# Attention scores: one head per 64-row tile instead of two heads over 98 rows with a zero half

### What is the reference?

```python
q = (x @ wq.T + bq).reshape(B, S, H, D).transpose(0, 2, 1, 3)   # B, S, H, D = 4, 1024, 16, 16
k = (x @ wk.T + bk).reshape(B, S, KV, D).transpose(0, 2, 1, 3)  # KV = 4
...
q = _apply_rope(q, cos, sin)
k = _apply_rope(k, cos, sin)
k = jnp.repeat(k, G, axis=1)                                    # G = 4
v = jnp.repeat(v, G, axis=1)
scores = jnp.einsum('bhqd,bhkd->bhqk', q, k)
scores = jnp.where(causal[None, None, :, :], -jnp.inf, scores)
attn = jax.nn.softmax(scores / sqrt(D), axis=-1)
out = jnp.einsum('bhqk,bhkd->bhqd', attn, v)
```

### What was edited?

Each head of a pair gets 64 partitions of its own (0 and 64 on), its stack on 48 of them and the row for the maxima behind it. The keys are kept once in each half, and there is no zero half, so nothing is cleared. Both kinds of score matmul read 48 or 49 rows from partition 0 or 64. The two heads of a pair always write to two banks, the mask is added to each bank by its own matmul, and the scores are issued two heads at a time, with one wait for both banks. Maximum units that were placed between the two heads of a pair come behind them. Buffers of the next phase that lay in the second half of the keys get a buffer of their own.

```diff
 PIECES = 3
 STACK = PIECES * D
-PAIR = 2 * STACK
-SHIFT = PAIR
-ROWS = PAIR + 2
+HALF = P // 2
+SHIFT = STACK
+ROWS = STACK + 1
...
-            "qs": sb("qs", [P, H // 2, S], F32R), "ks": sb("ks", [P, 2, KV, S], F32R),
+            "qs": sb("qs", [P, H // 2, S], F32R), "ks": sb("ks", [P, KV, S], F32R),
...
-        sp.dma_start(f32(kept["ks"][STACK * half:STACK * half + STACK, half, :, c * CW:c * CW + CW]),
+        sp.dma_start(f32(kept["ks"][HALF * half:HALF * half + STACK, :, c * CW:c * CW + CW]),
                      scratch["k"][c].rearrange("p (d g) s -> (p d) g s", g=KV)).then_inc(kept["qk_in"][c], 16)
...
-            sp.wait_ge(k_zero, 3)
             sp.wait_ge(shift_copied, 16)
-            sp.dma_start(f32(ks[SHIFT:SHIFT + 2, :, :, :]), scratch["shift"]).then_inc(kept["shift_in"], 16)
+            for half in range(2):
+                sp.dma_start(f32(ks[HALF * half + SHIFT:HALF * half + SHIFT + 1, :, :]), scratch["shift"])\
+                  .then_inc(kept["shift_in"], 16)
...
-            nc.gpsimd.memset(f32(ks[:, 0, :, :]), 0.0).then_inc(k_zero, 1)
...
-            nc.vector.memset(f32(ks[:, 1, 0:KV - 1, :]), 0.0).then_inc(k_zero, 1)
             statistics(0)
-            nc.vector.memset(f32(ks[:, 1, KV - 1, :]), 0.0).then_inc(k_zero, 1)
...
 def unit_scores(ps, bank, u):
 
-    width = u[3]
-    if 2 * width <= CW:
-        return ps[:, bank, 0:2 * width].rearrange("p (h k) -> p h k", h=2)
-    return ps[:, bank:bank + 2, 0:width]
+    return ps[:, bank:bank + 2, 0:u[3]]
...
-    one_bank = diagonal and 2 * width <= CW
     for half in range(2):
-        mm_ = nc.tensor.matmul(scores[:, half, :], qs[0:PAIR, 2 * g + pair, qt * P:qt * P + P],
-                               ks[0:PAIR, half, g, k0:k0 + width],
-                               start=not (one_bank and half), stop=not diagonal)
-        if diagonal and not one_bank:
+        rows = slice(HALF * half, HALF * half + STACK)
+        mm_ = nc.tensor.matmul(scores[:, half, :], qs[rows, 2 * g + pair, qt * P:qt * P + P],
+                               ks[rows, g, k0:k0 + width], start=True, stop=not diagonal)
+    if diagonal:
+        for half in range(2):
             mm_ = nc.tensor.matmul(scores[:, half, width - P:width], identb[:, :], future[:, :],
                                    start=False, stop=True)
-    if one_bank:
-        mm_ = nc.tensor.matmul(scores[:, :, width - P:width], identb[:, :],
-                               future[:, None, :].to_broadcast([P, 2, P]), start=False, stop=True)
...
-    return G * (groups_before(n) + rows_tile(n)) + G - 1
+    return G * (groups_before(n) + rows_tile(n)) + 2
...
-                        if G * k + i == rows_block(n) and n + 1 < NI:
+                        if G * k + i == rows_block(n) - 1 and n + 1 < NI:
                             shift_row(n + 1)
...
-                    for i in range(G):
-                        u = G * k + i
+                    for pair in range(2):
+                        u = G * k + 2 * pair
                         if (u == rows_block(n) and n + 1 < NI) or u == 0:
                             pe.wait_ge(mt_done, n + (2 if u else 1))
                             if u == 0:
 
                                 pe.wait_ge(unit_done, FIRST_ROWS_UNIT + 2)
-                        elif u >= len(BANKS_S):
-                            pe.wait_ge(exp_done, u - len(BANKS_S) + 1)
-                        nc.tensor.matmul(ps[:, score_bank(u), off:CW], ks[0:ROWS, i % 2, g, kt * P:kt * P + P],
-                                         qs[0:ROWS, 2 * g + i // 2, c * CW + off:c * CW + CW],
-                                         start=True, stop=True).then_inc(score_ready, 1)
-                        if u + 1 == rows_block(n) and n + 1 < NI:
+                        if u + 2 > len(BANKS_S):
+                            pe.wait_ge(exp_done, u + 2 - len(BANKS_S))
+                        for half in range(2):
+                            rows = slice(HALF * half, HALF * half + ROWS)
+                            nc.tensor.matmul(ps[:, score_bank(u + half), off:CW], ks[rows, g, kt * P:kt * P + P],
+                                             qs[rows, 2 * g + pair, c * CW + off:c * CW + CW],
+                                             start=True, stop=True).then_inc(score_ready, 1)
+                        if u + 2 == rows_block(n) and n + 1 < NI:
                             max_rows(n + 1)
-                        if i == 2 and k >= LAG:
+                        for i in (2 * pair, 2 * pair + 1):
+                            for m, unit in PLACED.get((n, j, i), ()):
+                                max_unit(m, *unit)
+                            if (n, j, i) in OWN_OUT_AT:
+                                out_unit(OWN_OUT_AT[n, j, i])
+                        if pair == 0 and k >= LAG:
                             weigh(k - LAG)
-                        for m, unit in PLACED.get((n, j, i), ()):
-                            max_unit(m, *unit)
-                        if (n, j, i) in OWN_OUT_AT:
-                            out_unit(OWN_OUT_AT[n, j, i])
```

More of the change, by code:

```diff
@@ L117, in load_queries @@
     sp.wait_ge(kept["qk_out"][c][1 + half], QK_STORED)
-    sp.dma_start(f32(kept["qs"][STACK * half:STACK * half + STACK, pairs, c * CW:c * CW + CW]),
+    sp.dma_start(f32(kept["qs"][HALF * half:HALF * half + STACK, pairs, c * CW:c * CW + CW]),
                  scratch["q"][c, half].rearrange("p (d j) s -> (p d) j s", d=D)[:, pairs, :]).then_inc(arrived, 16)
@@ L159, in phase_a1 @@
         w_abs, w_bw, w_bt, w_hi, w_lo = sem("w_abs"), sem("w_bw"), sem("w_bt"), sem("w_hi"), sem("w_lo")
-        const, fixed, k_zero = sem("const"), sem("fixed"), sem("k_zero")
+        const, fixed = sem("const"), sem("fixed")
         x_in = [sem(f"x_in{c}") for c in range(NC)]
@@ L688, in early_buffers @@
     parts = stage[:, :].rearrange("p (s n) -> p s n", n=CW)
-    halves = [qs[:, i, :] for i in range(4)] + [ks[:, 0, i, :] for i in range(2)]
-    columns = [ks[:, 1, i, :].rearrange("p (k s) -> p k s", k=KE) for i in range(2)]
+    more = sb("more", [P, 4, S], F32R)
+    halves = [qs[:, i, :] for i in range(4)] + [ks[:, i, :] for i in range(2)]
+    columns = [more[:, i, :].rearrange("p (k s) -> p k s", k=KE) for i in range(2)]
     halves += [qs[:, 4 + i, :] for i in range(4)]
     ring = [tuple(h.rearrange("p (e n) -> p e n", e=NIBBLES) for h in halves[2 * i:2 * i + 2]) for i in range(RING)]
-    out_weights = [ks[:, i, 2:4, :].rearrange("p a (m e) -> p (a m) e", e=E) for i in range(2)]
+    out_weights = [a[:, 2:4, :].rearrange("p a (m e) -> p (a m) e", e=E) for a in (ks, more)]
     return {"qkvh": sb("qkvh", [P, KE, 3 * E], F32R), "qkvl": sb("qkvl", [P, KE, 3 * E], F32R),
@@ L901, in _ @@
                 for half in range(2):
-                    sp.dma_start(f32(qs[SHIFT + half:SHIFT + half + 1, 2 * g:2 * g + 2, c * CW:c * CW + CW]),
+                    sp.dma_start(f32(qs[HALF * half + SHIFT:HALF * half + SHIFT + 1, 2 * g:2 * g + 2, c * CW:c * CW + CW]),
                                  f32(mt[2 * half:2 * half + 2, n % 2, :])).then_inc(shift_in[n % 2], 16)
@@ L1047, in weigh @@
                 mm_.then_inc(pv_done, 1)
-            pe.wait_ge(kept["shift_in"], 16)
+            pe.wait_ge(kept["shift_in"], 32)
             max_rows(0)
@@ L1579, in build @@
 def build(nc, d):
-    scratch = {"shift": nc.dram_tensor("shift_scratch", [2, 2, KV, S], F32, kind="Internal").ap(),
+    scratch = {"shift": nc.dram_tensor("shift_scratch", [1, KV, S], F32, kind="Internal").ap(),
                "q": nc.dram_tensor("q_scratch", [NC, 2, PIECES, P, CW], F32, kind="Internal").ap(),
@@ L1636, in lay_out @@
         "bias_rows": np.stack([i["L0_attn_bo"], i["L0_ffn_bias"]]),
-        "shift_rows": np.repeat(np.eye(2, dtype=np.float32), KV * S, axis=1).reshape(2, 2, KV, S),
+        "shift_rows": np.ones((1, KV, S), np.float32),
         "w_qkv": i["L1_attn_w_qkv"].T,
```

### Where does the old version spend its time?

The page is one execution under the profiler, slowest core; times in us unless marked ns, Lnnn a source line. Parts: engine busy times, 40 slices in busy tenths (PEclk is TensorE's granted clock), DMA queues, the critical chain, the costliest instruction groups (busy, mean ns, idle before and its releaser), DMA issues. The chain is left out here.

```text
span 363.5 us, 4743 instructions; the slowest of 8 cores (358.7 to 363.5 us)
## 1 busy us (share of the span) xinstructions
PE 316.7 (87%) x1758; PEld 221.3 (61%) x1758; DVE 256.0 (70%) x326; ACT 177.8 (49%) x331; POOL 154.3 (42%) x130
## 2 busy tenths in 40 slices
PE   0777888999999999799998857998799977999995
PEld 0457766655545645445444525886678766888884
DVE  6967856669896776953535989699969999931113
ACT  1415110434577775656967732654389913364221
POOL 7135610011432503603312763659544746675430
PEclk9998965569999999969999985999999998999999
DMA  7926798900000101002220201224131110002001
GB/s 196 203 71 171 188 258 212 240 33 1 4 0 22 38 2 59 0 2 60 57 62 0 60 0 52 65 58 104 50 81 57 53 65 2 0 0 60 0 2 58
DMA packets 14618, 24.03 MB, mean 66 GB/s; under 512 B 2770, under 2 KB 5842, under 8 KB 14594
## 3 DMA queue, kind: packets, MB, share of 16 engines
q1 hardware_dynamic: 14596, 23.74, 24.6%
HBM read 19.21 MB, written 4.52 MB: 65 GB/s over the span
## 5 line engine op out<-in xcount | busy, mean ns | idle before, releaser
L586 DVE TENSOR_REDUCE kept_mx<-t_ps 128x2 f32<-128x1024 f32 x64 | 62.9, 1019 | 23.0 <-PE t_ps L568 20.8
L979 ACT ACTIVATE t_pr<-t_ps 128x512 f32<-128x512 f32 (+3 forms) x128 | 49.5, 438 | 45.2 <-PE t_ps L1066 44.0
L1066 PE MATMUL t_ps<-kept_qs,kept_ks 98*128 98x512 f32 (+3 forms) x192 | 63.1, 397 | 2.9 <-ACT t_pr L979 2.1
L568 PE MATMUL t_ps<-kept_ks,kept_qs 96*128 96x512 f32 (+3 forms) x176 | 60.6, 426 | 4.7 <-DVE kept_mx L586 4.4
L943 POOL TENSOR_SCALAR_AFFINE_SELECT t_pr<-t_pr 128x512 f32<-128x512 f32 x32 | 21.5, 672 | 100.3 <-ACT t_pr L979 100.3
L1066 PEld LDWEIGHTS t_ps<-kept_qs,kept_ks 98*128 98x128 f32 x192 | 36.0, 203 | 23.8 <-ACT t_pr L979 15.5
L568 PEld LDWEIGHTS t_ps<-kept_ks,kept_qs 96*128 96x128 f32 x176 | 35.0, 222 | 25.0 <-DVE kept_mx L586 18.2
L1264 POOL TENSOR_TENSOR b_fl<-b_gg,b_fh 128x512 fp32r<-128x512 f32 x23 | 34.9, 1516 | 29.9 <-ACT b_fh L1317 29.7
L976 ACT ACTIVATE t_pr<-t_ps,kept_prefix 128x512 f32<-128x512 f32 x64 | 39.3, 689 | 14.9 <-PE t_ps L1066 14.4
L1044 PE MATMUL t_ps<-t_pr,kept_vv 128*32 128x512 f32 (+3 forms) x384 | 42.6, 517 | 1.8 <-POOL t_pr L943 1.5
L1496 DVE TENSOR_TENSOR b_gg<-b_ps,b_gg 128x512 f32<-128x512 f32 x24 | 16.3, 678 | 35.0 <-ACT b_gg L1310 35.0
(11 more groups left out here) (223 smaller groups left out, 717.1 us busy)
## 6 DMA issues: line engine op xcount, KB each, us to landing
kept_qs<-q_scratch SPq DMA_DIRECT2D x4, 576.0 KB, 7.7
q_scratch<-a_qh SPq DMA_DIRECT2D x4, 512.0 KB, 5.5
early_stage<-in_w_swiglu SPq DMA_DIRECT2D x4, 512.0 KB, 3.9
early_stage<-in_gu_codes SPq DMA_DIRECT2D x8, 256.0 KB, 2.5
early_stage<-in_gu_scales SPq DMA_DIRECT2D x64, 32.0 KB, 2.1
kept_ks<-k_scratch SPq DMA_DIRECT2D x4, 384.0 KB, 5.9
a_xb<-in_x SPq DMA_DIRECT2D x2, 512.0 KB, 7.6
q_scratch<-a_ql SPq DMA_DIRECT2D x4, 256.0 KB, 5.7
```

The source lines that it names most:

```text
L568: mm_ = nc.tensor.matmul(scores[:, half, :], qs[0:PAIR, 2 * g + pair, qt * P:qt * P + P], ks[0:PAIR, half, g, k0:k0 + width], start=not (o ...
L586: return nc.vector.tensor_reduce(dst, scores, AX_X, ALU.max)
L979: nc.scalar.activation(pr[:, k % P_SLOTS, i, off:CW], ps[:, score_bank(G * k + i), off:CW], ACT.Exp, scale=float(D) ** -0.5).then_inc(exp_ ...
L1066: nc.tensor.matmul(ps[:, score_bank(u), off:CW], ks[0:ROWS, i % 2, g, kt * P:kt * P + P], qs[0:ROWS, 2 * g + i // 2, c * CW + off:c * CW + ...
```

### How long did it take before?

| | before |
|---|---|
| time, median of 3 runs | 366.67 us (366.12 to 366.94) |
| span of the profiled execution, slowest core | 363.5 us |
| spans of the eight cores | 358.7 to 363.5 us |
| PE busy, whole span | 316.7 us (87%) |
| DVE busy | 256.0 us (70%) |
| ACT busy | 177.8 us (49%) |
| POOL busy | 154.3 us (42%) |
| score matmuls, L1066, x192 | 63.1 us busy |
| maximum matmuls, L568, x176 | 60.6 us busy |
| value matmuls, L1044, x384 | 42.6 us busy |
| maxima on DVE, L586, 128x1024 x64 | 62.9 us busy |
| exponentials on ACT, L979 and L976 | 49.5 and 39.3 us busy |

### What was expected?

TensorE was taken to bound the attention stage: 30 us saved by pairing, less 8 to 10 for masks, left 20 us; another 5 went to waits and VectorE. So 366.7 minus 15, predicted as 352 us, range 341 to 365.

### Did it help?

Run time went up by 11.6%.

The changed kernel takes 409.89 us (407.05 to 412.07, six runs) against 366.63 us for the kernel before on the same chip: a ratio of 1.116, 95% interval 1.111 to 1.120. The forecast was 352 us. The cores of the changed kernel lie far apart in one and the same execution (377.2 to 405.3 us), and the slowest sets the time, so the text looks at several cores.

What follows compares the result with a forecast made beforehand.

Steps and rivals of the forecast that it cites:

- TensorE sets the pace of the stage: Attention stage, roughly 60 to 210 us: TensorE is busy 19.26 and 19.96 of 20 us at full granted clock.
- Two heads run side by side and save half the streaming, 30 us: Attention score and maximum matmuls: 73,000 and 65,000 or so columns take 59 us; run in pairs, 30 us less.
- Some 50 units break the stream twice more, at 0.1 us each: Attention masks: some 50 units break twice more at 0.1 us, 24 units issue two masks, costing 8 to 10 us.
- A pair of scores waits for one more exponential, and with VectorE's share that takes 5 us of the gain: Attention stage: VectorE's 15.3 of 20 us caps the gain, and three banks mean a stricter wait; 5 us lost.
- The dropped zeroing gives nothing: Start of the kernel: the zeroing of the keys lies under the loads, so dropping it is given nothing.
- The strongest way to the other side is that the tiles do not overlap, 380 us: Attention: row tiles do not overlap, leaving mask breaks (10 us) and stricter bank wait (4 us); 380 us; slower overall 0.15.

### Why was the prediction wrong?

**The main cause of the 43 us is TensorE's clock, which the prediction took as given.** Its sum put durations at full clock on both sides. Before the change, after the slow loads at the start of the attention, the clock rose from 1.2 to 2.4 GHz between 76 and 84 us and stayed there for most of the stage. In the changed kernel the score matmuls stream for half the time, with more than twice as many changes of tile shape (193 in the stage, 81 before), and the granted clock stays at 0.50 for long stretches, on the slowest core in nearly every window from 60 to 160 us and from 220 to 240 us. Of the 41.8 us by which that core's span is above the slowest of before (405.3 against 363.5 us), some 37 us lie in the attention stage (175.9 against 138.9 us).

The traces show it without any other run. The same stretch of work, from the fourth to the fifth copy of the row maxima, on core 3 before, on core 3 after, and on core 0 of that same execution after. The columns are the stretch, its length, the busy time (instructions) of TensorE, of its weight loads, of VectorE, ScalarE and GpSimd, then the clock, the DMA share and GB/s:

```profile
110.47:133.73 23.26, 23.22 (x148) 12.66 (x152) 17.21 (x21) 16.40 (x35) 5.91 (x6) 1.00 0.07 24
127.27:150.52 23.25, 20.29 (x150) 7.81 (x150) 17.37 (x20) 16.82 (x34) 5.89 (x7) 1.00 0.08 24
129.48:162.87 33.39, 31.33 (x150) 10.82 (x150) 17.65 (x20) 16.81 (x34) 5.86 (x6) 0.56 0.05 16
```

At full clock the changed kernel takes as long as the one before, 23.3 us; at a mean clock of 0.56 it takes 10.1 us more, with the same 150 matmuls, and VectorE and ScalarE are busy for the same time to 0.5 us.

Adding work confirms it: with every pair of maximum matmuls issued twice the kernel became faster, 1.070 of the time of before instead of 1.116, and the stage fell from 163.8 to 146.9 us in the median of the cores. With all rows in both kinds of matmul, everything else as changed, the kernel took 1.032 of the time of before and the stage 145.7 us.

The page "TensorE: Matmul & The Clock Gate" of the Trainium skill (Part 1, What's actually happening) says that the default state is the throttled one and that activity releases it. The traces agree in part: both kernels are at 0.50 on entering the stage, and the one before leaves it between 76 and 84 us. But with a matmul over all rows added ahead of each maximum unit, TensorE counted as busy 20.00 of 20 us in six windows of one core and stayed at 0.50, so the busy time of the profile is not the activity that releases it.

**Step by step:**

- *TensorE sets the pace of the stage.* Right for the kernel before: busy 19.26 and 19.96 of 20 us.
- *Two heads run side by side and save half the streaming, 30 us.* Right that they do, too large in size. At full clock on core 1 after, a pair of 512 columns takes 0.51 us from the start of the first to the end of the second, where two in a row took 0.64 to 0.73 us. From the start of such a score pair to the start of the maximum pair behind it are 0.33 us (median of 101 at full clock), where two full-row matmuls took 0.46. That is 0.13 us saved where the sum had half, 0.23: the pair streams for 0.21 us, and another 0.12 us pass before the next pair.
- *Some 50 units break the stream twice more, at 0.1 us each.* About right at full clock, in number and in size: 112 more changes of tile shape in the stage (193 against 81), 0.10 us from a mask to tiles and 0.10 to 0.12 us from maximum tiles to a mask. A full-row matmul of 512 columns ahead of a pair of tiles costs 0.2 us at full and 0.3 us at half clock, and so does a score pair straight ahead of value matmuls. The page "TensorEngine Tiling (Array Packing)" of the Trainium skill (Tiling Modes, Key Properties) says that changing the mode drains TensorE; the trace of before agrees, where the next matmul starts 0.32 us after a score matmul of 512 columns if it is a value matmul (128*32), and 0.23 us after if it has the same shape. What the prediction did not ask is what the breaks do to the clock: with tiles in the maximum matmuls alone, which border on masks and on full-row scores, the clock stayed at half past 120 us and the stage took 160.2 us, against 147.6 us with tiles in the scores alone.
- *A pair of scores waits for one more exponential, and with VectorE's share that takes 5 us of the gain.* Too small. At full clock nothing of the gain was left, as the stretch of 23.3 us above shows. On core 1 of the changed kernel, from 100 to 140 us at clock 1.00, VectorE did the same 18 maxima of 1024 columns as in the same 40 us before, and ScalarE was busy 29.77 us against 29.11. TensorE was busy 33.76 of the 40 us, where it had been busy 39.21, and turned the rest into waiting:

```profile
core 1: us, PE busy (x) PEld busy (x) DVE busy (x) ACT busy (x) POOL busy (x), PEclk, DMA share, GB/s
100.00:120.00 20.00, 16.67 (x122) 6.49 (x118) 15.11 (x18) 14.69 (x27) 7.72 (x7) 1.00 0.01 1
120.00:140.00 20.00, 17.09 (x126) 6.50 (x124) 15.02 (x18) 15.09 (x30) 5.25 (x5) 1.00 0.08 27
```

  Its waits there were for exponentials (4.9 us in the 40; none before). With three score banks a pair can be issued only when all but one of the exponentials before it are done. With all rows and the new order the stretch from the fourth to the fifth copy took 25.6 us at full clock, and the whole stage 8 us more than before (145.7 against 137.8 us), with 5.2 us of wait for exponentials before the widest score matmuls instead of 1.2; the extra mask matmuls are also in there. So at full clock the new order and masks cost 2.3 us of such a stretch, and the tiles in both kinds of matmul give the same 2.3 us back; tiles in one kind alone give 0.2 to 0.3 us.
- *The dropped zeroing gives nothing.* Right: the first copy of the row maxima starts at 58 us in the median of the cores in both kernels.
- *The strongest way to the other side is that the tiles do not overlap, 380 us.* That rival was the wrong one. They do overlap, and the time was 30 us above it. With all rows in both kinds of matmul, which is close to that rival, the kernel took 1.032 of the time of before, which is 378 us where the one before takes 366.6, so 380 us were near for what the rival named; some 5 us of that run's loss lie ahead of the stage, where it clears more rows. A rival that asked what a less busy TensorE does to its own clock was missing, although the trace of before has the half clock from 60 to 76 us.

**Thinner stream or breaks?** Counted in the attention stage of each trace: changes of tile shape on one core; streaming, an estimate from the columns at 2.4 GHz, with matmuls that run side by side counted once; median of the eight cores for clock and length.

| kernel | changes of shape | streaming, us | clock | stage, us |
|---|---|---|---|---|
| before | 81 | 77 | 0.92 | 137.8 |
| all rows in both kinds | 89 | 77 | 0.94 | 145.7 |
| tiles in the scores alone | 177 | 63 | 0.91 | 147.6 |
| changed, maximum pairs twice | 194 | 63 | 0.90 | 146.9 |
| tiles in the maxima alone | 223 | 63 | 0.79 | 160.2 |
| changed | 193 | 49 | 0.66 | 163.8 |
| changed, without masks | 89 | 43 | 0.64 | 158.7 |
| changed, a full-row matmul ahead of each maximum unit | 323 | 67 | 0.54 | 244.5 |

With as many changes of shape, 14 us more streaming brings the clock back (0.66 to 0.90): the thinner stream is a cause. At the same streaming, 46 more changes of shape go with a lower clock (0.91 to 0.79), and at still more streaming 323 changes with the lowest of all: the breaks count too. Without the masks the changes are as few as with all rows in both kinds, and the clock is low all the same: a thin stream is enough, with no more breaks than a kernel has that keeps its clock.

**What stays open.** How the two add up was not measured. The traces are of three chips, and the two runs with tiles in one kind of matmul differ also in which matmuls border on each other. Whether a fourth score bank would have let the gain of the tiles through was not tried.

### What carries over to other kernels?

A change that makes TensorE's work thinner, in a stage where VectorE and ScalarE are nearly as long, can lose the clock for the whole stage; price it once at full and once at half clock, and look in the kernel before for how the stage gets out of half clock. Keep matmuls of one tile shape together, because a change of shape costs 0.1 to 0.2 us at full and up to 0.3 us at half clock and the profile's busy share does not show it. Two tiles side by side saved 0.13 us of 0.46 and not half, so price them from the starts of successive pairs. Issuing two heads at a time with three banks cost TensorE waits for exponentials; four banks might avoid them, which no run here shows. To tell clock from work, compare one stretch of work between two cores of the same execution that had different clocks.

### What did the runs show of the hardware that was not expected?

- The same program can stay long at either level. In one execution of the kernel with the full-row matmul ahead of each unit, core 7 stayed at 0.50 from 60 to 280 us while core 6, with the same program, rose between 100 and 120 us and then stayed at 1.00 until 220 us; their spans are 481.0 and 401.6 us. Core 7's TensorE counted as busy 18.77 to 20.00 of 20 us all the while, so a full busy share does not mean that the clock will rise.
- Added work can make the kernel faster: 192 more matmuls, 1.070 instead of 1.116 of the time of before.
- Around a full-row matmul between tiles the weights are not loaded ahead: in that same run the weight loads stood idle for 0.24 us before such a step at full clock and for 0.44 us at half.
- Pairs of tiles do not follow each other at the rate of their columns: at full clock a score pair of 512, 384, 256 or 128 columns is followed by a maximum pair after 0.33, 0.28, 0.22 or 0.16 us, each 0.11 to 0.12 us more than the streaming, where full-row matmuls of 512 columns follow each other after 0.23 us.
